# Row maxima that write the biased logits to SBUF, and a subtraction tile by tile in place

## The chip, the cores and the metric

The kernel runs on one core of one Trainium2 chip. The metric is the device time of one execution in microseconds (us); lower is better. The core has four compute engines that matter here, each with its own instruction queue: TensorE (PE in the profile; PEld is its weight load), VectorE (DVE), ScalarE (ACT) and GpSimd (POOL). SyncE (SP) only issues DMAs.

## The reference

x has shape (8, 200, 288, 128) in fp32: 8 batches of 57600 tokens of 128 channels. Cut to what matters:

```python
def _gn(v, G=32, eps=1e-5):              # per batch and group of 4 channels, over all tokens
    g = v.reshape(B_, H_, W_, G, C_ // G)
    m = jnp.mean(g, axis=(1, 2, 4), keepdims=True)
    s = jnp.var(g, axis=(1, 2, 4), keepdims=True)
    return ((g - m) / jnp.sqrt(s + eps)).reshape(v.shape)

pat_k = pattern @ Wk.T + bk
qry = jnp.einsum('bnld,ed->bnle', _gn(x), Wq) + bq
weight = jnp.einsum('kd,bnld->bnlk', pat_k, qry) / jnp.sqrt(128)
weight = jax.nn.softmax(weight, axis=3)                  # over K = 128
return x + jnp.einsum('bnlk,kd->bnld', weight, pattern)
```

Per token there are 128 logits, a softmax over them, a mix of 128 pattern rows, and an addition to x.

## The kernel before

A batch is cut into 50 chunks of 128 partitions x 9 tokens; a chunk gives 3 groups, and a group is 3 tiles of 128 tokens. One step handles one group, so a batch has 150 steps (STEPS) and the whole program 1200 (G). The normalization is folded into the weights: M_sb is the logit matrix scaled by the channels' inverse deviation, bias_sb the row that belongs to it. Both are made per batch, from bn_stats over the next batch's data (`pair_stats`, line 326), which VectorE issues one or two at a time among the steps of the batch before: STATS_FROM spreads 160 of them over steps 0 to 133. The first in a step stands between the maxima and the subtraction, a second one after the reciprocal. The last batch has none to make.

For a group g the work passes through the engines like this, each hand-over a semaphore:

- TensorE `turn_x` (L478): three transposes of x to PSUM xT_ps; ScalarE `evacuate_x` (L273) copies them to xT_sb.
- TensorE `logits` (L495): three fp32 products into logit_ps (two PSUM banks, BANKS = 2). Before it writes, it waits for the group two behind to be done with its bank.
- VectorE `largest` (L372): per tile one tensor_tensor_reduce, which adds bias_sb, writes the sum back to logit_ps and keeps the row's maximum in top (a second recorded instruction, DVE_READ_ACCUMULATOR2_ANT). Semaphore `maxed`.
- VectorE `shift` (L379): one TENSOR_TENSOR for the three tiles, logit_ps minus top, to shift_sb (RING = 3 buffers). Semaphore `shifted`. Before it writes, it waits for `logits_turned` of group g - 3.
- TensorE `turn_logits` (L503): three transposes of shift_sb into turn_ps; ScalarE `exponential` (L287) to prob_sb.
- TensorE `mix` (L510): three products with the pattern and a column of ones, so that the row sum comes along; VectorE `reciprocal` (L388); ScalarE `scale` (L280), three activations to y_sb.
- GpSimd (L260): one TENSOR_TENSOR of 128x384 adds y_sb to x in place, all in SBUF; every third one releases the store of a chunk, issued by ScalarE. SyncE reloads buffers.

The order on each engine is written out by hand. TensorE in step s: `turn_x(s)`, `logits(s-1)`, `turn_logits(s-3)`, `mix(s-4)`. ScalarE in step s: `evacuate_x(s)`, a store if due, `scale(s-5)`, `exponential(s-3)`. VectorE in the step of group g: wait for the logits of g, `largest(g)`, first statistics, `shift(g)`, `reciprocal(g-3)`, second statistics if there is one. Around steps 137 to 147 of a batch come the small instructions that close the statistics of the next one; the last of them on VectorE is `scale_rows` (L363), a TENSOR_SCALAR of A_sb (128x128, SBUF) by the per-partition scalar rstd into M_sb (SBUF), one per batch; and `bias` (L367) adds bias_c (SBUF) to a PSUM product into bias_sb.

Of the kernel before, what the change touches and what calls it, by code (L numbers as in the profile page):

```python
# [5 lines left out]
ALU = mybir.AluOpType  # L6
# [4 lines left out]
P = 128  # L11
TILES = 3
# [14 lines left out]
RING = 3  # L27
BANKS = 2
LOWEST = -3.0e38
# [14 lines left out]
def program(nc, x, pattern, Wq, bq, Wk, bk, out):  # L44
    B, H, W_, C = x.shape
    K = pattern.shape[0]
# [15 lines left out]
    with ExitStack() as ctx:  # L62
        def sb(name, shape, dt=F32):
            return ctx.enter_context(nc.sbuf_tensor(name, shape, dt))

        def sem(name):
            return ctx.enter_context(nc.semaphore(name))
# [4 lines left out]
        shift_sb = sb("shift_sb", [P, RING, TILES * K])  # L72
        top = sb("top", [P, RING, TILES])
# [16 lines left out]
        bias_sb = sb("bias_sb", [P, K])  # L90
# [13 lines left out]
        def banks(name):  # L104
            return ctx.enter_context(nc.psum_tensor(name, [P, BANKS, 512], F32))

        xT_ps = banks("xT_ps")
        logit_ps = banks("logit_ps")
# [7 lines left out]
        maxed = sem("maxed")  # L116
        shifted = sem("shifted")
        logits_turned = sem("logits_turned")
# [22 lines left out]
        def wait_group(eng, done, g):  # L141
            if g >= 0:
                eng.wait_ge(done, g + 1)
# [15 lines left out]
        def tile(ap, buf, t, width=P, step=P):  # L159
            return ap[:, buf, t * step:t * step + width]  # L160
# [146 lines left out]
        def _(dve):  # L307
# [59 lines left out]
                link(b, 9, dve.tensor_tensor(bias_sb[:, :], logit_ps[:, 0, SPARE:SPARE + K], bias_c[:, :], ALU.add))  # L367

            def largest(g):
                for t in range(TILES):  # L370
                    own = tile(logit_ps, g % BANKS, t)
                    last = dve.tensor_tensor_reduce(own, own, bias_sb[:, :], 1.0, LOWEST, ALU.add, ALU.max,  # L372
                                                    top[:, g % RING, t:t + 1])
                last.then_inc(maxed, 1)

            def shift(g):
                wait_group(dve, logits_turned, g - RING)
                dve.wait_ge(maxed, g + 1)
                dve.tensor_tensor(shift_sb[:, g % RING, :].rearrange("p (t k) -> p t k", t=TILES),  # L379
                                  logit_ps[:, g % BANKS, 0:TILES * K].rearrange("p (t k) -> p t k", t=TILES),  # L380
                                  top[:, g % RING, :].unsqueeze(2).broadcast_to((P, TILES, K)),
                                  ALU.subtract).then_inc(shifted, 1)

            def reciprocal(g):
                wait_group(dve, scaled, g - RING)
# [22 lines left out]
            for g in range(G):  # L408
                b, k = divmod(g, STEPS)
                due = stats_due(b, k)  # L410
                dve.wait_ge(logits_ready, g + 1)
                if k == 0 and b > 0:
                    bias(b)
                if k == MOMENTS_AT and b + 1 < B:
                    moments(b + 1)
                largest(g)
                for p, group in due[:1]:
                    pair_stats(b + 1, p, group)
                shift(g)
                if g >= RECIP_LAG:  # L420
                    reciprocal(g - RECIP_LAG)
                for p, group in due[1:]:
                    pair_stats(b + 1, p, group)
                if b + 1 < B:
                    if k == SUM_AT:
                        sum_of_means(b + 1)
                    if k == MEAN_AT:
                        deviations(b + 1)
                    if k == SQUARES_AT:
                        sum_of_squares(b + 1)  # L430
                    if k == SCALE_AT:
                        scale_rows(b + 1)
# [4 lines left out]
        def _(pe):  # L437
# [13 lines left out]
            def mean_product(b):  # L451
                pe.wait_ge(norm_dve, b * NORM_DVE + 1)
                pe.matmul(logit_ps[:, MEAN_AT % BANKS, SPARE:SPARE + NG], mean_w[:, :], mean_sum[:, :],  # L453
                          start=True, stop=True).then_inc(norm_pe, 1)

            def moment_products(b):
                pe.wait_ge(norm_dve, b * NORM_DVE + 5)
                for i in range(2):
                    last = pe.matmul(logit_ps[:, MOMENTS_AT % BANKS, SPARE + i:SPARE + i + 1],  # L459
                                     by_channel[:, i].rearrange("p g e -> p (g e)"),  # L460
                                     mean_w[:, 0:1], start=True, stop=True)
                last.then_inc(norm_pe, 1)

            def bias_product(b):
                pe.wait_ge(norm_dve, b * NORM_DVE + 8)
                pe.matmul(logit_ps[:, 0, SPARE:SPARE + K], neg_mean[:, :].broadcast_to((P, P)),  # L466
                          M_sb[:, b % 2, :], start=True, stop=True).then_inc(norm_pe, 1)
# [12 lines left out]

            def logits(g):
                b, k = divmod(g, STEPS)
                wait_group(pe, shifted, g - BANKS)
                if b + 1 < B:
                    if k == MEAN_AT:
                        mean_product(b + 1)
                    if k == MEAN_AT + BANKS:
                        pe.wait_ge(norm_dve, (b + 1) * NORM_DVE + 3)
                    if k == MOMENTS_AT:
                        moment_products(b + 1)  # L490
                if k == 0 and b > 0:
                    bias_product(b)
                pe.wait_ge(x_cols, g + 1)
                for t in range(TILES):
                    last = pe.matmul(tile(logit_ps, g % BANKS, t), tile(xT_sb, g % RING, t), M_sb[:, b % 2, :],  # L495
                                     start=True, stop=True)
                last.then_inc(logits_ready, 1)
# [20 lines left out]
            for s in range(G + MIX_LAG):  # L518
                if s < G:
                    turn_x(s)  # L520
                if 0 <= s - 1 < G:
                    logits(s - 1)
                if 0 <= s - TURN_LAG < G:
                    turn_logits(s - TURN_LAG)
                if 0 <= s - MIX_LAG < G:
                    mix(s - MIX_LAG)
# [26 lines left out]
```

## Time and profile before

| | before |
|---|---|
| device time, median of 3 runs | 2515.49 us (2514.18 to 2515.91) |
| the profiled execution, its own time | 2514.35 us |
| its span in the profile | 2512.5 us |
| PE busy | 2410.4 us (96%) |
| DVE busy | 2223.6 us (88%) |
| ACT busy | 2086.8 us (83%) |
| POOL busy | 1227.1 us (49%) |
| mean rate of all DMA | 265 GB/s |

Busy time is the union of an engine's instructions. A listing in order of time gives start and duration of each in us; instructions of one engine overlap at their ends, so what one costs its engine is the distance from its start to the next start. An arrow in square brackets tells how long the engine was idle before it and what ended that.

### The profile page before, as it was taken

The page shows a single profiled execution, that of the slowest core. Times are in us where ns is not written, and L with a number is a line of the kernel's source. Part 1 is how long each engine was busy: PE and PEld are TensorE (multiplying, and loading weights), DVE is VectorE, ACT ScalarE, POOL GpSimd, SP SyncE. Part 2 cuts the span into 40 slices and gives each one's busy share as a digit, 9 for nine tenths or more (in the row PEclk, how much of TensorE's full clock was granted, in tenths as well). Part 3 has the DMA queues.
Part 4 walks back from the last instruction along what each step waited for, and adds up shares of the span by engine and source line. Part 5 has one row for each costly group of instructions (what it writes and reads, how often), then busy time and mean ns, then how long its engine had stood idle before and what let it go on. Part 6 is the DMA issues. An engine that isn't in the chain of part 4 may idle for free.

```text
span 2512.5 us, 72695 instructions
## 1 busy us (share of the span) xinstructions
PE 2410.4 (96%) x21672; PEld 2407.3 (96%) x21672; DVE 2223.6 (88%) x10958; ACT 2086.8 (83%) x6001; POOL 1227.1 (49%) x1241
## 2 busy tenths in 40 slices
PE   0499999999999999999999999999999999999998
PEld 0499999999999999999999999999999999999998
DVE  6899998999989998999989999899998999877776
ACT  0288888888888888888888888888888888888887
POOL 0154545545555555455455454554555545545454
PEclk9999999999999999999999999999999999999999
DMA  9868886788868888688876888768886787534563
GB/s 391 340 232 296 307 288 245 252 299 299 295 223 275 296 299 294 214 286 299 296 274 222 302 297 292 258 240 298 305 289 233 265 297 270 199 134 171 190 208 125
DMA packets 162383, 665.52 MB, mean 265 GB/s; under 512 B 18256, under 2 KB 18640, under 8 KB 162000
## 3 DMA queue, kind: packets, MB, share of 16 engines
q1 hardware_dynamic: 103680, 424.72, 49.8%
q10 hardware_dynamic: 58320, 236.15, 24.5%
q8 instruction: 184, 3.01, 0.5%
q14 instruction: 199, 1.63, 0.2%
HBM read 424.87 MB, written 235.93 MB: 263 GB/s over the span
## 4 chain that ended last, share of the span: by engine, by line
PE 95%; DMA 2%; DVE 1%; SPq 1%; issue 0%; ACT 0%; POOLq 0%; POOL 0%; DVEq 0%; ACTq 0%
PE logit_ps L495 32%; PE mix_ps L510 32%; PE turn_ps L503 16%; PE xT_ps L478 16%; DMA slab<-in_x_dram 2%; DVE stats L326 1%; SPq L166 1%; PE logit_ps L459 0%; ACT y_sb L280 0%; PE logit_ps L466 0%; POOLq L62 0%; PE logit_ps L453 0%; POOL x_sb L260 0%; DVE logit_ps L372 0%; DVE shift_sb L379 0%
## 5 line engine op out<-in xcount | busy, mean ns | idle before, releaser
L260 POOL TENSOR_TENSOR x_sb<-x_sb,y_sb 128x384 f32<-128x384 f32 x960 | 962.4, 1003 | 917.0 <-ACT y_sb L280 916.4
L372 DVE CUSTOM_DVE_ANT_0 logit_ps<-logit_ps,bias_sb 128x128 f32<-128x128 f32 x3600 | 953.6, 321 | 216.4 <-PE logit_ps L495 198.7
L280 ACT ACTIVATE y_sb<-mix_ps,rsum 128x128 f32<-128x128 f32 x3600 | 1058.3, 365 | 41.4 <-DVE rsum L388 9.2
L495 PE MATMUL logit_ps<-M_sb,xT_sb 128*128 128x128 f32 x7200 | 1002.8, 275 | 1.8 <-DVE shift_sb L379 1.7
L510 PE MATMUL mix_ps<-pat_aug,prob_sb 128*128 128x129 f32 x7200 | 1001.2, 275 | 0.8 <-ACT prob_sb L287 0.8
L495 PEld LDWEIGHTS logit_ps<-M_sb,xT_sb 128*128 128x128 f32 x7200 | 899.7, 192 | 2.6 <-DVE shift_sb L379 2.2
L510 PEld LDWEIGHTS mix_ps<-pat_aug,prob_sb 128*128 128x128 f32 x7200 | 898.4, 192 | 1.4 <-issue 0.8
L273 ACT ACTIVATE xT_sb<-xT_ps 128x384 f32<-128x384 f32 x1200 | 588.5, 490 | 373.2 <-PE xT_ps L478 351.2
L379 DVE TENSOR_TENSOR shift_sb<-logit_ps,top 128x384 f32<-128x384 f32 x1200 | 656.0, 547 | 28.6 <-DVE top L372 0.9
L326 DVE BATCH_NORM_STATS2 stats<-slab 128x6 f32<-128x360 f32 x1280 | 662.0, 529 | 5.9 <-DMA slab<-in_x_dram 5.9
L287 ACT ACTIVATE prob_sb<-turn_ps 128x384 f32<-128x384 f32 x1200 | 599.7, 500 | 3.2 <-PE turn_ps L503 3.2
L503 PE MATMUL turn_ps<-ident,shift_sb 128*128 128x128 f32 x3600 | 589.1, 273 | 0.0
L372 DVE DVE_READ_ACCUMULATOR2_ANT top<- 128x1 f32 x3600 | 514.9, 143 | 0.0
L478 PE MATMUL xT_ps<-ident,x_sb 128*128 128x128 f32 x2880 | 471.3, 273 | 0.0
L503 PEld LDWEIGHTS turn_ps<-ident,shift_sb 128*128 128x128 f32 x3600 | 434.2, 141 | 0.0
L260 POOL TENSOR_TENSOR slab<-slab,y_sb 128x384 f32<-128x384 f32 x240 | 240.6, 1002 | 251.7 <-ACT y_sb L280 251.7
L478 PEld LDWEIGHTS xT_ps<-ident,x_sb 128*128 128x128 f32 x2880 | 346.9, 141 | 0.0
L388 DVE RECIPROCAL rsum<-mix_ps 128x3 f32<-128x3 f32 x1200 | 208.7, 174 | 3.3 <-PE mix_ps L510 2.3
L478 PE MATMUL xT_ps<-ident,slab 128*128 128x128 f32 x720 | 118.9, 275 | 0.5 <-DVE bias_sb L367 0.5
L478 PEld LDWEIGHTS xT_ps<-ident,slab 128*128 128x128 f32 x720 | 87.7, 143 | 0.7 <-DVE bias_sb L367 0.7
L453 PEld LDWEIGHTS logit_ps<-mean_sum,mean_w 128*128 128x128 f32 x16 | 2.6, 206 | 75.6 <-issue 75.6
L453 PE MATMUL logit_ps<-mean_sum,mean_w 128*128 128x32 f32 x16 | 2.8, 256 | 75.4 <-DVE mean_sum L342 75.4
(43 smaller groups left out, 72.4 us busy)
## 6 DMA issues: line engine op xcount, KB each, us to landing
slab<-in_x_dram SPq DMA_DIRECT2D x400, 576.0 KB, 6.5
x_sb<-in_x_dram SPq DMA_DIRECT2D x320, 576.0 KB, 4.9
out_dram<-x_sb ACTq DMA_DIRECT2D x320, 576.0 KB, 4.7
out_dram<-slab ACTq DMA_DIRECT2D x80, 576.0 KB, 3.1
Wk_sb<-in_L_conv_Wk_dram ACTq DMA_DIRECT2D x1, 64.0 KB, 4.3
pat_aug<-in_L_conv_pattern_dram ACTq DMA_DIRECT2D x1, 64.0 KB, 5.5
Wq_sb<-in_L_conv_Wq_dram ACTq DMA_DIRECT2D x1, 64.0 KB, 6.7
bq_sb<-in_L_conv_bq_dram ACTq DMA_DIRECT2D x1, 0.5 KB, 8.6
```

The costliest lines, as they stand in the source:

```text
L260: pool.tensor_tensor(group_columns(g), group_columns(g), y_sb[:, g % RING, :], ALU.add).then_inc(added, 1)
L273: act.activation(xT_sb[:, g % RING, :], xT_ps[:, g % BANKS, 0:TILES * P], ACT.Copy).then_inc(x_cols, 1)
L280: last = act.activation(tile(y_sb, g % RING, t), tile(mix_ps, g % BANKS, t, C, W1), ACT.Copy, scale=rsum[:, g % RING, t:t + 1])
L287: act.activation(prob_sb[:, g % RING, :], turn_ps[:, g % BANKS, 0:TILES * P], ACT.Exp).then_inc(probs, 1)
L326: done = dve.bn_stats(stats[:, group, p, :], view[:, :, :, group, :])
L372: last = dve.tensor_tensor_reduce(own, own, bias_sb[:, :], 1.0, LOWEST, ALU.add, ALU.max, top[:, g % RING, t:t + 1])
L379: dve.tensor_tensor(shift_sb[:, g % RING, :].rearrange("p (t k) -> p t k", t=TILES), logit_ps[:, g % BANKS, 0:TILES * K].rearrange("p (t k ...
L388: dve.reciprocal(rsum[:, g % RING, :], sums).then_inc(recips, 1)
L478: last = pe.transpose(tile(xT_ps, g % BANKS, t), x_now[:, t * C:(t + 1) * C], ident[:, :])
L495: last = pe.matmul(tile(logit_ps, g % BANKS, t), tile(xT_sb, g % RING, t), M_sb[:, b % 2, :], start=True, stop=True)
L503: last = pe.transpose(tile(turn_ps, g % BANKS, t), tile(shift_sb, g % RING, t), ident[:, :])
L510: last = pe.matmul(tile(mix_ps, g % BANKS, t, W1, W1), tile(prob_sb, g % RING, t), pat_aug[:, :], start=True, stop=True)
```

## The change

`largest` writes logits plus bias to shift_sb instead of back to logit_ps; the wait for `logits_turned` of group g - 3 moves from `shift` to the head of `largest`. `shift` subtracts in place in shift_sb, as three tensor_scalar instructions with the tile's column of top as per-partition scalar. TensorE's `logits` waits for `maxed` of group g - 2 instead of `shifted`.

```diff
             def largest(g):
-                for t in range(TILES):
-                    own = tile(logit_ps, g % BANKS, t)
-                    last = dve.tensor_tensor_reduce(own, own, bias_sb[:, :], 1.0, LOWEST, ALU.add, ALU.max,
+                wait_group(dve, logits_turned, g - RING)
+                for t in range(TILES):
+                    last = dve.tensor_tensor_reduce(tile(shift_sb, g % RING, t), tile(logit_ps, g % BANKS, t),
+                                                    bias_sb[:, :], 1.0, LOWEST, ALU.add, ALU.max,
                                                     top[:, g % RING, t:t + 1])
                 last.then_inc(maxed, 1)
 
             def shift(g):
-                wait_group(dve, logits_turned, g - RING)
                 dve.wait_ge(maxed, g + 1)
-                dve.tensor_tensor(shift_sb[:, g % RING, :].rearrange("p (t k) -> p t k", t=TILES),
-                                  logit_ps[:, g % BANKS, 0:TILES * K].rearrange("p (t k) -> p t k", t=TILES),
-                                  top[:, g % RING, :].unsqueeze(2).broadcast_to((P, TILES, K)),
-                                  ALU.subtract).then_inc(shifted, 1)
+                for t in range(TILES):
+                    own = tile(shift_sb, g % RING, t)
+                    last = dve.tensor_scalar(own, own, top[:, g % RING, t:t + 1], None, ALU.subtract)
+                last.then_inc(shifted, 1)
...
             def logits(g):
                 b, k = divmod(g, STEPS)
-                wait_group(pe, shifted, g - BANKS)
+                wait_group(pe, maxed, g - BANKS)
```

## Rows read from the trace of the kernel before

**Rows 1.** The page's first part: busy time of each engine

```profile
PE 2410.4 (96%) x21672; PEld 2407.3 (96%) x21672; DVE 2223.6 (88%) x10958; ACT 2086.8 (83%) x6001; POOL 1227.1 (49%) x1241
```

**Rows 2.** The page's fourth part: the chain that ended last, shares

```profile
PE 95%; DMA 2%; DVE 1%; SPq 1%; issue 0%; ACT 0%; POOLq 0%; POOL 0%; DVEq 0%; ACTq 0%
```

**Rows 3.** Stretches: PE, PEld, DVE, ACT, POOL busy, clock, DMA share, GB/s

```profile
1010.00:1265.00 255.00, 255.00 (x2302) 255.00 (x2301) 236.79 (x1175) 223.72 (x639) 128.30 (x128) 1.00 0.79 275
2210.00:2490.00 280.00, 280.00 (x2527) 280.00 (x2527) 210.64 (x1122) 234.95 (x702) 141.14 (x141) 1.00 0.49 169
```

**Rows 4.** The waits (us in total, times, longest), TensorE

```profile
PE logit_ps L495 <- DVE shift_sb L379: 1.7, 1, 1.7
```

**Rows 5.** The page's fifth part, costliest groups of instructions, and bias by form

```profile
L260 POOL TENSOR_TENSOR x_sb<-x_sb,y_sb 128x384 f32<-128x384 f32 x960 | 962.4, 1003 | 917.0 <-ACT y_sb L280 916.4
...
L367 DVE TENSOR_TENSOR bias_sb<-logit_ps,bias_c 128x128 f32<-128x128 f32 x8 | 2.3, 292 | 5.2 <-PE logit_ps L495 4.3 <-PE logit_ps L466 1.0
```

**Rows 6.** Timeline, fourth batch, a step with one statistics and the next

```profile
1039.56 0.30 DVE L372 CUSTOM_DVE_ANT_0 logit_ps<-logit_ps,bias_sb 128x128 f32<-128x128 f32 x1 [0.20 <-PE logit_ps L495]
...
1040.28 0.53 DVE L326 BATCH_NORM_STATS2 stats<-slab 128x6 f32<-128x360 f32 x1
...
1040.41 1.00 POOL L260 TENSOR_TENSOR slab<-slab,y_sb 128x384 f32<-128x384 f32 x1 [0.99 <-ACT y_sb L280]
...
1040.72 0.54 DVE L379 TENSOR_TENSOR shift_sb<-logit_ps,top 128x384 f32<-128x384 f32 x1
...
1041.18 0.17 DVE L388 RECIPROCAL rsum<-mix_ps 128x3 f32<-128x3 f32 x1
...
1041.56 0.30 DVE L372 CUSTOM_DVE_ANT_0 logit_ps<-logit_ps,bias_sb 128x128 f32<-128x128 f32 x1 [0.21 <-PE logit_ps L495]
...
1043.17 0.17 DVE L388 RECIPROCAL rsum<-mix_ps 128x3 f32<-128x3 f32 x1
...
1043.26 0.51 DVE L326 BATCH_NORM_STATS2 stats<-slab 128x6 f32<-128x360 f32 x1
1043.35 0.49 PE L503 MATMUL turn_ps<-ident,shift_sb 128*128 128x128 f32 x3
...
1043.68 0.28 DVE L372 CUSTOM_DVE_ANT_0 logit_ps<-logit_ps,bias_sb 128x128 f32<-128x128 f32 x1
```

**Rows 7.** Line 363, all eight: duration min/median/max in ns

```profile
L363 DVE TENSOR_SCALAR M_sb<-A_sb,rstd x8: 285/294/507, 97.5 to 2200.0; 128x128 f32<-128x128 f32 x8
```

**Rows 8.** Timeline, line 363 with GpSimd idle, then with GpSimd adding

```profile
97.47 0.28 DVE L363 TENSOR_SCALAR M_sb<-A_sb,rstd 128x128 f32<-128x128 f32 x1 [0.74 <-POOL rstd L245]
...
1598.90 1.00 POOL L260 TENSOR_TENSOR x_sb<-x_sb,y_sb 128x384 f32<-128x384 f32 x1 [1.12 <-ACT y_sb L280]
1598.92 0.56 DVE L379 TENSOR_TENSOR shift_sb<-logit_ps,top 128x384 f32<-128x384 f32 x1
...
1599.48 0.51 DVE L363 TENSOR_SCALAR M_sb<-A_sb,rstd 128x128 f32<-128x128 f32 x1
```

**Rows 9.** Timeline, start of the first batch, VectorE back to back

```profile
110.92 0.18 DVE L388 RECIPROCAL rsum<-mix_ps 128x3 f32<-128x3 f32 x1
...
111.13 0.88 ACT L280 ACTIVATE y_sb<-mix_ps,rsum 128x128 f32<-128x128 f32 x3 [0.44 <-DVE rsum L388]
...
112.09 1.02 POOL L260 TENSOR_TENSOR slab<-slab,y_sb 128x384 f32<-128x384 f32 x1 [14.73 <-ACT y_sb L280]
112.13 0.56 DVE L379 TENSOR_TENSOR shift_sb<-logit_ps,top 128x384 f32<-128x384 f32 x1
```

**Rows 10.** Timeline, last batch, no statistics

```profile
2301.95 0.17 DVE L388 RECIPROCAL rsum<-mix_ps 128x3 f32<-128x3 f32 x1
...
2302.51 0.30 DVE L372 CUSTOM_DVE_ANT_0 logit_ps<-logit_ps,bias_sb 128x128 f32<-128x128 f32 x1 [0.39 <-PE logit_ps L495]
...
2303.23 1.00 POOL L260 TENSOR_TENSOR x_sb<-x_sb,y_sb 128x384 f32<-128x384 f32 x1 [0.99 <-ACT y_sb L280]
...
2303.46 0.56 DVE L379 TENSOR_TENSOR shift_sb<-logit_ps,top 128x384 f32<-128x384 f32 x1
```

## The prediction

> **What bounds the kernel now.** I read the page's busy table first, then the chain that ended last, then two stretches of the steady state, then the waits. The busy table gives TensorE 96% of the span and VectorE 88% [rows 1]. The chain that ended last is 95% TensorE, its four lines in turn [rows 2]. In a stretch of the fourth batch TensorE is busy in 255.00 of 255.00 us and VectorE in 236.79; in the last batch, which makes no statistics, TensorE is busy in 280.00 of 280.00 us and VectorE in 210.64. The granted clock is 1.00 in both, the 2.4 GHz level [rows 3]. TensorE waited for the subtraction 1.7 us in all [rows 4]. So TensorE sets the end, and one step of one group takes 2.00 us of it: the first maximum of a group starts at 1039.56 and that of the next at 1041.56 [rows 6]. A faster VectorE can give nothing but those 1.7 us. The question is whether VectorE stays under 2.00 us a step, and how far.
>
> **VectorE's step now.** Most instructions overlap the tail of the one before by some 0.09 us, so the cost is start to start. In a step with one statistics instruction: three maxima with their accumulator reads from 1039.56 to 1040.28, statistics to 1040.72, shift to 1041.18, reciprocal 0.09 (in the step after, 1043.17 to 1043.26), together 1.70 us. VectorE then waits for the next logits, by about 0.2 to 0.3 us [rows 6]. A batch but the last has 134 steps with statistics and 160 such instructions, so 26 steps have a second one, 0.42 us after the reciprocal (1043.26 to 1043.68) [rows 6]. Mean: 1.70 + 26/134 x 0.42 = 1.78 us against 2.00. Seven batches have 938 steps with statistics; 7 x 16 + 150 = 262 steps have none.
>
> **What the change moves at no cost.** The maxima write 128x128 to SBUF and not to PSUM. No row has a maximum that writes SBUF. The nearest have PSUM and SBUF in and SBUF out: the bias addition, 292 ns alone [rows 5], beside 0.30 us for a maximum that waited [rows 6]. The difference is 0.01 us either way, and I take 0. The wait for the transposes of group g-3 moves ahead of the maxima. Behind it stand the maxima, statistics and reciprocal, but in TensorE's order those transposes stand ahead of the end of logits g+1, and the maxima of g wait for logits g: the group whose maxima start at 1039.56 has its transposes from 1043.35 for 0.49 us [rows 6], and the maxima three groups on start at 1039.56 + 3 x 2.00 = 1045.56, 1.7 us after them. Price 0; if VectorE lags, the distance grows. TensorE's logits now wait for the maxima of g-2 and no longer the subtraction. That removes at most the 1.7 us [rows 4], which fall in the filling of the pipeline. No DMA issue and no other queue moves.
>
> **What it adds.** One TENSOR_TENSOR of 128x384, 0.46 us start to start [rows 6], becomes three TENSOR_SCALARs of 128x128, SBUF to SBUF, with a per-partition scalar from SBUF. The kernel has the same form eight times, line 363: 285 ns at the least, median 294, longest 507 [rows 7]. Less the 0.09 us overlap that all neighbours show it is 0.20 start to start, bounded by 0.085 (the reciprocal of 3 elements, the least any instruction here takes) and 0.285 (no overlap). Taken: 3 x 0.20 = 0.60, so +0.14 a step (bounds -0.20 and +0.40). By that alone the mean is 1.92 us, still under 2.00, and the time would not change. The Trainium skill, "VectorE: DVE Perf Modes", states 58 cycles at 0.96 GHz plus the elements over the mode's factor for SBUF to SBUF (section "The TRN2 errata"), and a factor of 2 for this operation in fp32 (section "The perf-mode tier table"). That would be 127 ns each, an estimate, by which VectorE would even gain 0.08 us a step; the forecast below would become about 2960. No row here shows such an instruction behind another.
>
> **The term that decides.** The longest of the eight, 507 ns, started at 1599.48, while GpSimd's addition ran from 1598.90 to 1599.90, and ended at 1599.99, 0.09 us after that addition. The one with an idle GpSimd, at 97.47, took 0.285 us. The TENSOR_TENSOR at 1598.92 ran beside the same addition in 0.56 us, about the 0.54 of another step [rows 6, 8]. So this form of instruction, and not the one it replaces, seems to finish only after GpSimd's addition. (The other six lie near the median of 294 [rows 7], about as short as the one with GpSimd idle, so one row carries this.) The Trainium skill, "SBUF — State Buffer", section "Who interferes with whom", says that a VectorE instruction in a 2-port mode and a GpSimd instruction exclude each other for the whole instruction; the 507 ns agree with it.
> GpSimd adds once per step for 1.00 us (mean 1003 ns over the 960 of 1200 that add to x_sb) [rows 5], and now starts 0.31 us before the subtraction (1040.41 against 1040.72) [rows 6], and 0.23 before it without statistics (2303.23 against 2303.46) [rows 10]. So the first subtraction would be held at once. The question is where this settles, as GpSimd's addition itself waits for ScalarE's scaling, and that for the reciprocal. The start shows it, where VectorE runs back to back [rows 9]. Count from the start of the reciprocal, 110.92. Scaling starts 0.21 later, at 111.13, and GpSimd's addition at 112.09, +1.17. VectorE's shift starts at 112.13, +1.21, and reads its input later yet. With an addition of 1.00 us, GpSimd is done at +2.17, the first subtraction at +2.17 + 0.09 = +2.26, the other two at +2.66, and the next reciprocal starts 0.09 earlier, at +2.57. The lag doesn't heal, because each reciprocal releases the addition that holds the next subtraction. With a second statistics instruction the subtraction comes at +1.63, still inside the addition, and the period is the same 2.57: the extra 0.42 us is hidden.
> So with statistics the step goes from 2.00 to 2.57, 938 x 0.57 = 535 us.
> Without statistics the subtraction comes earlier. At TensorE's pace it is held: it starts 1.52 after the reciprocal (2301.95 to 2303.46), the addition 1.28 after (2303.23) [rows 10]. Back to back it starts 0.09 + 0.95 = +1.04 (0.95 from the first maximum to shift, 2302.51 to 2303.46), ahead of the addition at +1.17, which may then come between the three subtractions. If it does each time, the first subtraction takes to 1.24, the addition to 2.24, the second ends at 2.33, the third at 2.53, and the next reciprocal starts at 2.44, +0.44 a step; if never, VectorE falls back to TensorE's 2.00. Nothing here decides, so I take +0.2: 262 x 0.2 = 52 us; bounds 0 and 115.
> Sum, against the profiled execution's own 2514.35 us (its span 2512.5 and 1.85 around it; the median of the runs is 2515.49, 1.1 above): 2514 + 535 + 52 = 3101 us. Bounds of the same case: with 0.085 per subtraction the period is 2.34, 2514 + 319 + 0 = 2833; with 0.285 it is 2.74, 2514 + 694 + 115 = 3323.
>
> **Rivals.**
> 1. *VectorE wins the close race half the time.* The margin is 0.04 us [rows 9]. Let the three subtractions pass ahead of the addition in half of the steps with one statistics instruction. Such a step is 1.70 + 0.14 = 1.84. Mean over 134 steps: (54 x 1.84 + 80 x 2.57) / 134 = 2.28, so 2514 + 938 x 0.28 = 2777 us. For it: the margin. Against: the two-statistics steps put VectorE far behind the addition again, and an addition that gets between two subtractions costs as much.
> 2. *No slower (the other side).* Either the 507 ns were something else, or the subtractions pass first whenever VectorE is back to back. Then one-statistics steps take 1.84 and only the 26 others are held at 2.57: (108 x 1.84 + 26 x 2.57) / 134 = 1.98, under 2.00, TensorE stays the bound and the time is 2514 to 2520. It decides as soon as the mean is below 2.00. For it: only a single row shows a held instruction, and there is room for lateness, as the shift that starts at 1040.72 is wanted by the transposes of 1043.35 [rows 6]. Against: the row's end fits the addition's end to 0.09.
> 3. *No holding, but the three can't overlap.* 0.285 each: +0.40 a step, (108 x 2.10 + 26 x 2.52) / 134 = 2.18, 2514 + 938 x 0.18 = 2683 us.
>
> **How the numbers follow.** Forecast case 0.62, rival 1 0.17, rival 2 0.16, rival 3 0.05. The prediction is the forecast's 3101. The range 2560 to 3330 takes in its bounds and rivals 1 and 3, and leaves out rival 2 and the ends: about 0.8. Within 0.2% (5 us), about what a measurement of this kernel can tell from no change, holds 0.14 of rival 2; faster by more would need a TensorE that is not at 255.00 of 255.00, 0.01; slower 0.85.
>
> **What would show it.** In the changed kernel's profile: VectorE becomes the engine of the chain and TensorE's busy share falls to about 78%, waiting for the subtraction; the first TENSOR_SCALAR of a group lasts about 1 us and ends 0.09 after GpSimd's addition, the second and third some 0.3 with 0.20 between starts; the period with statistics is 2.57 and shorter in the last batch; maxima and statistics keep their durations. It is wrong if the first TENSOR_SCALAR ends before the addition that began ahead of it, or if the additions grow longer or start later in its place.

## The result and the profile after

The changed kernel took 2991.19 us, the median of 4 runs (2990.49 to 3009.93), against 2515.7 us before: a ratio of 1.1927, 95% interval 1.1854 to 1.1999. The prediction was 3101 us, with 2560 to 3330 as its range. The profiled run took 3009.93 us. Two more executions, which the interval takes in, took 3027.62 and 2990.49 us. Run again later, the same kernel took 3039.31 us (3035.21 to 3046.07), and the last experiment shows where its runs differ. The page of the changed kernel, first part and chain that ended last, against [rows 1, 2]:

```profile
PE 2643.7 (88%) x21672; PEld 2434.5 (81%) x21672; DVE 2935.3 (98%) x13358; ACT 1972.9 (66%) x6001; POOL 1271.1 (42%) x1241
...
DVE 71%; PE 15%; issue 10%; DMA 2%; SPq 1%; DVEq 1%; ACT 1%; ACTq 0%; POOLq 0%; POOL 0%
```

VectorE was 88% busy and is now 98%; it is 71% of the chain, where TensorE was 95%. TensorE's share fell to 88% and not to the 78% that was forecast: its busy time also grew, from 2410 to 2644 us, with the same number of matmuls. The busy times of `logits` and `turn_logits` by themselves are unchanged (1003 and 589 us), that of `mix` grew from 1001 to 1072. The other 162 of the 233 us are then less overlap between groups of matmuls, which now stand apart. Nor does TensorE wait for the subtraction, as was forecast (1.4 us in all), but for the exponential:

```profile
PE mix_ps L510 <- ACT prob_sb L287: 261.4, 952, 0.9
```

On ScalarE the exponential of a step stands behind the scaling, and the scaling waits for VectorE's reciprocal: ScalarE sat idle 908 us ahead of the scaling, where it was 41 before. So what arrives late is the reciprocal, which stands behind the subtractions on VectorE.

The costliest groups of instructions (busy us, mean ns of one, idle before):

```profile
L381 DVE TENSOR_SCALAR shift_sb<-shift_sb,top 128x128 f32<-128x128 f32 x3600 | 1567.0, 489 | 9.3
L260 POOL TENSOR_TENSOR x_sb<-x_sb,y_sb 128x384 f32<-128x384 f32 x960 | 996.3, 1038 | 1277.0 <-ACT y_sb L280 1277.0
...
L372 DVE CUSTOM_DVE_ANT_0 shift_sb<-logit_ps,bias_sb 128x128 f32<-128x128 f32 x3600 | 820.6, 275 | 25.9 <-PE logit_ps L495 23.0
...
L372 DVE DVE_READ_ACCUMULATOR2_ANT top<- 128x1 f32 x3600 | 285.7, 79 | 0.0
```

The same groups before, for VectorE:

```profile
L372 DVE CUSTOM_DVE_ANT_0 logit_ps<-logit_ps,bias_sb 128x128 f32<-128x128 f32 x3600 | 953.6, 321 | 216.4 <-PE logit_ps L495 198.7
...
L379 DVE TENSOR_TENSOR shift_sb<-logit_ps,top 128x384 f32<-128x384 f32 x1200 | 656.0, 547 | 28.6 <-DVE top L372 0.9
...
L372 DVE DVE_READ_ACCUMULATOR2_ANT top<- 128x1 f32 x3600 | 514.9, 143 | 0.0
```

Three subtractions cost VectorE 1567 us of busy time, where one TENSOR_TENSOR a step cost 656. Their mean is 489 ns against a least of 261. The maxima became shorter, which was not forecast: 275 ns where they were 321 before, and their accumulator reads 79 instead of 143. GpSimd's additions grew from 1003 to 1038 ns in the mean.

Stretches with the subtractions alone count the steps. The column after the length is VectorE's busy time in them and, in brackets, their number; three make a step. First a stretch with statistics, then the last batch without:

```profile
500.00:800.00 300.00, 161.76 (x361) 1.00 0.63 228
...
2700.00:2980.00 280.00, 157.97 (x419) 1.00 0.47 168
```

361 subtractions in 300 us are 120.3 steps, 2.49 us each (before: 2.00, forecast: 2.57). In the last batch 419 in 280 us are 139.7 steps, 2.00 us each, as before (forecast: 2.20). One step with statistics in order of time, put together from narrow stretches so that the three subtractions stand apart; to be read beside [rows 6, 9]:

```profile
1244.64 0.17 DVE L388 RECIPROCAL rsum<-mix_ps 128x3 f32<-128x3 f32 x1
1244.73 0.25 DVE L372 CUSTOM_DVE_ANT_0 shift_sb<-logit_ps,bias_sb 128x128 f32<-128x128 f32 x1
...
1244.90 0.88 ACT L280 ACTIVATE y_sb<-mix_ps,rsum 128x128 f32<-128x128 f32 x3 [0.82 <-DVE rsum L388]
...
1244.92 0.28 DVE L372 CUSTOM_DVE_ANT_0 shift_sb<-logit_ps,bias_sb 128x128 f32<-128x128 f32 x1
...
1245.34 0.53 DVE L326 BATCH_NORM_STATS2 stats<-slab 128x6 f32<-128x360 f32 x1
...
1245.78 0.27 DVE L381 TENSOR_SCALAR shift_sb<-shift_sb,top 128x128 f32<-128x128 f32 x1
...
1245.86 1.05 POOL L260 TENSOR_TENSOR slab<-slab,y_sb 128x384 f32<-128x384 f32 x1 [1.43 <-ACT y_sb L280]
...
1245.97 1.03 DVE L381 TENSOR_SCALAR shift_sb<-shift_sb,top 128x128 f32<-128x128 f32 x1
...
1246.92 0.28 DVE L381 TENSOR_SCALAR shift_sb<-shift_sb,top 128x128 f32<-128x128 f32 x1
...
1247.11 0.17 DVE L388 RECIPROCAL rsum<-mix_ps 128x3 f32<-128x3 f32 x1
```

The reciprocal at 1244.64 releases ScalarE's scaling, and that releases GpSimd's addition at 1245.86, 1.22 us later (1.17 in [rows 9]). VectorE's first subtraction starts at 1245.78, 0.08 ahead of the addition, and takes 0.27. The second, at 1245.97, takes 1.03: it ends at 1247.00, and the addition at 1245.86 + 1.05 = 1246.91. The third takes 0.28, and the next reciprocal starts at 1247.11: a period of 2.47 us. That reciprocal releases the addition that will hold the next group's second subtraction. Over the whole trace 1099 of the 3600 subtractions last over 350 ns. Every one of them ends 0.08 to 0.09 us after an instruction of GpSimd ended, and no subtraction begins and ends inside an addition. A step with two statistics instructions:

```profile
1264.42 0.17 DVE L388 RECIPROCAL rsum<-mix_ps 128x3 f32<-128x3 f32 x1
1264.51 0.50 DVE L326 BATCH_NORM_STATS2 stats<-slab 128x6 f32<-128x360 f32 x1
...
1265.64 1.00 POOL L260 TENSOR_TENSOR slab<-slab,y_sb 128x384 f32<-128x384 f32 x1 [1.42 <-ACT y_sb L280]
...
1265.99 1.11 DVE L381 TENSOR_SCALAR shift_sb<-shift_sb,top 128x128 f32<-128x128 f32 x3
...
1267.03 0.17 DVE L388 RECIPROCAL rsum<-mix_ps 128x3 f32<-128x3 f32 x1
```

Here the second statistics put the subtractions at 1265.99, 0.35 us into the addition, so the first is held. From reciprocal to reciprocal it is 1267.03 - 1264.42 = 2.61 us. Mean of both kinds: (108 x 2.47 + 26 x 2.61) / 134 = 2.50, the 2.49 of the stretch. Counted over the trace, from first subtraction to first subtraction, the 938 steps with statistics take 472 us more than before. The 262 others take 21 us more, 19 of them in the 112 steps at the ends of the first seven batches (0.17 us each) and 2 in the last batch. The start and the end make up the rest of the 496 us by which the profiled run is longer.

### The profile page after: what moved, and what is told of

It is laid out like the page before. It is cut to its first block, busy times and chain, and to the rows that moved or that the text cites. A ratio compares the mean times of both kernels' runs of the same rounds, so it can differ in the third digit from the quotient of the medians.

```text
span 3008.1 us, 75067 instructions
## 1 busy us (share of the span) xinstructions
PE 2643.7 (88%) x21672; PEld 2434.5 (81%) x21672; DVE 2935.3 (98%) x13358; ACT 1972.9 (66%) x6001; POOL 1271.1 (42%) x1241
## 4 chain that ended last, share of the span: by engine, by line
DVE 71%; PE 15%; issue 10%; DMA 2%; SPq 1%; DVEq 1%; ACT 1%; ACTq 0%; POOLq 0%; POOL 0%
DVE shift_sb L381 42%; DVE shift_sb L372 19%; DVE stats L326 6%; PE mix_ps L510 5%; PE logit_ps L495 5%; DVE rsum L388 3%; PE xT_ps L478 2%; PE turn_ps L503 2%; DMA slab<-in_x_dram 2%; SPq L166 1%; DVE top L372 1%; DVEq L143 1%; ACT y_sb L280 0%; ACT prob_sb L287 0%; PE logit_ps L459 0%
## 5 line engine op out<-in xcount | busy, mean ns | idle before, releaser
L381 DVE TENSOR_SCALAR shift_sb<-shift_sb,top 128x128 f32<-128x128 f32 x3600 | 1567.0, 489 | 9.3
L260 POOL TENSOR_TENSOR x_sb<-x_sb,y_sb 128x384 f32<-128x384 f32 x960 | 996.3, 1038 | 1277.0 <-ACT y_sb L280 1277.0
L510 PE MATMUL mix_ps<-pat_aug,prob_sb 128*128 128x129 f32 x7200 | 1072.4, 285 | 261.4 <-ACT prob_sb L287 261.4
L372 DVE CUSTOM_DVE_ANT_0 shift_sb<-logit_ps,bias_sb 128x128 f32<-128x128 f32 x3600 | 820.6, 275 | 25.9 <-PE logit_ps L495 23.0
L273 ACT ACTIVATE xT_sb<-xT_ps 128x384 f32<-128x384 f32 x1200 | 607.7, 506 | 116.1 <-PE xT_ps L478 115.5
L326 DVE BATCH_NORM_STATS2 stats<-slab 128x6 f32<-128x360 f32 x1280 | 654.8, 523 | 6.3 <-DMA slab<-in_x_dram 6.3
L260 POOL TENSOR_TENSOR slab<-slab,y_sb 128x384 f32<-128x384 f32 x240 | 250.4, 1043 | 344.7 <-ACT y_sb L280 344.7
L372 DVE DVE_READ_ACCUMULATOR2_ANT top<- 128x1 f32 x3600 | 285.7, 79 | 0.0
```

The lines of the kernel that those rows point to most:

```text
L260: pool.tensor_tensor(group_columns(g), group_columns(g), y_sb[:, g % RING, :], ALU.add).then_inc(added, 1)
L273: act.activation(xT_sb[:, g % RING, :], xT_ps[:, g % BANKS, 0:TILES * P], ACT.Copy).then_inc(x_cols, 1)
L326: done = dve.bn_stats(stats[:, group, p, :], view[:, :, :, group, :])
L372: last = dve.tensor_tensor_reduce(tile(shift_sb, g % RING, t), tile(logit_ps, g % BANKS, t), bias_sb[:, :], 1.0, LOWEST, ALU.add, ALU.max, ...
L381: last = dve.tensor_scalar(own, own, top[:, g % RING, t:t + 1], None, ALU.subtract)
L510: last = pe.matmul(tile(mix_ps, g % BANKS, t, W1, W1), tile(prob_sb, g % RING, t), pat_aug[:, :], start=True, stop=True)
```

## The experiments

Theory: a tensor_scalar from SBUF to SBUF finishes only after a running addition of GpSimd, and the reciprocal behind the subtractions keeps the two in step. First rival: three short instructions are simply too many for VectorE. Further ones stand with each run.

### Take the addition away, or shorten it

GpSimd's addition over 1, 192 or 288 of its 384 columns; nothing else differs from the changed kernel. (The second run's label says 288 by mistake: that kernel adds 192 columns, as its expectation says.)

```diff
-                pool.tensor_tensor(group_columns(g), group_columns(g), y_sb[:, g % RING, :],
-                                   ALU.add).then_inc(added, 1)
+                pool.tensor_tensor(group_columns(g)[:, 0:N], group_columns(g)[:, 0:N],
+                                   y_sb[:, g % RING, 0:N], ALU.add).then_inc(added, 1)
```

> The changed kernel, but GpSimd's addition covers 1 of its 384 columns (the rest of the addition is left out, so the output is not the reference's). Holding theory: the subtractions are held only while GpSimd adds, so all 3600 last about 0.27 us, VectorE needs 0.09 + 3 x 0.21 + 0.44 + 3 x 0.20 = 1.76 us a step plus 0.08 for second statistics, TensorE is the bound again, 2515 us. Rival (three short instructions are too many for VectorE, whatever GpSimd does): stays near 2990 us.

Measured: 2514.77 us, ratio to before 0.9995 (0.9986 to 1.0004). Line 381 with min/median/max in ns, and the addition's line:

```profile
L381 DVE TENSOR_SCALAR shift_sb<-shift_sb,top x3600: 264/280/991, 107.3 to 2504.5; 128x128 f32<-128x128 f32 x190
```

```profile
L260 POOL TENSOR_TENSOR x_sb<-x_sb,y_sb x960: 184/191/313, 173.2 to 2509.8; 128x1 f32<-128x1 f32 x192
```

The median subtraction takes 280 ns and the whole slowdown is gone, with all instructions of VectorE in place. Only 7 of the 3600 last over 350 ns, counted over the trace. Each of them ends 0.08 us after a TENSOR_TENSOR of line 241, one of GpSimd's instructions for the statistics, which stayed. The first rival falls: with three subtractions VectorE still fits into TensorE's 2.00 us.

> The changed kernel, but GpSimd's addition covers 192 of 384 columns, about 0.5 us (half of the addition is left out). Holding theory: a held subtraction ends 0.084 us after the addition, so holds shrink to at most 0.6 us. Back to back the addition would end at 1.65 us after the reciprocal, the held second subtraction at 1.73, the third at 1.93, period 1.84, with a second statistics instruction 2.27, mean 1.92, below TensorE's 2.00: 2515 to 2560 us. Rival (an extra cost per step that does not depend on the addition's length): near 2990 us.

Measured: 2609.47 us, ratio 1.037 (1.0354 to 1.0385), above the expected 2515 to 2560. The addition's line of the page, then the subtractions in a stretch with statistics:

```profile
L260 POOL TENSOR_TENSOR x_sb<-x_sb,y_sb 128x192 f32<-128x192 f32 x960 | 600.4, 626 | 1351.5 <-ACT y_sb L280 1351.5
```

```profile
500.00:700.00 200.00, 89.47 (x286) 1.00 0.80 280
```

The addition takes 0.63 us and not 0.5, as it has a fixed part (0.19 us for one column), and that is what the expectation missed. 286 subtractions in 200 us are 2.10 us a step.

> The changed kernel, with GpSimd's addition over 288 of its 384 columns (a quarter of the addition is left out). Holding theory: by 195 ns for 1 column and 1003 for 384, 288 take 0.80 us, 0.20 less than all, and each held step shortens by those 0.20: the mean step with statistics goes from 2.50 to 2.30 us, 2514 + 938 x 0.30 = 2795 us, up to 2830 with steps without statistics. With 192 columns it was 2609. Rival (no dependence on the length beyond a threshold): near 2990 us or near 2610.

Measured: 2814.37 us, ratio 1.1181 (1.1162 to 1.12), expected 2795 to 2830. The same stretch:

```profile
500.00:700.00 200.00, 99.28 (x262) 1.00 0.73 250
```

That is 2.29 us a step. With 192, 288 and 384 columns the addition takes 0.63, 0.83 and 1.04 us in the mean, and the step 2.10, 2.29 and 2.49: each 0.2 us of addition adds 0.2 us to the step. What the hold costs follows the length of the addition.

### What is it in the subtraction?

The kernel before, with only its one subtraction replaced by three that read PSUM:

```diff
-                dve.tensor_tensor(shift_sb..., logit_ps..., top..., ALU.subtract).then_inc(shifted, 1)
+                for t in range(TILES):
+                    last = dve.tensor_scalar(tile(shift_sb, g % RING, t), tile(logit_ps, g % BANKS, t),
+                                             top[:, g % RING, t:t + 1], None, ALU.subtract)
+                last.then_inc(shifted, 1)
```

> The kernel before, with only its one subtraction replaced by three tensor_scalar instructions that read PSUM and write SBUF; maxima write PSUM as before. Holding theory, if it needs source and destination in SBUF: none lasts over 0.4 us. By the 352 ns of the one such instruction with a PSUM source and a scalar, less 0.09, it is 0.26 each, +0.33 us a step, mean 2.11: about 2620 us (2515 to 2700). Rival (the per-partition scalar from SBUF is what is held): subtractions near 1 us and 2900 us or more.

Measured: 2591.45 us, ratio 1.03 (1.0284 to 1.0315). The subtractions' line, and one step in order of time:

```profile
L380 DVE TENSOR_SCALAR shift_sb<-logit_ps,top x3600: 321/340/353, 107.1 to 2580.3; 128x128 f32<-128x128 f32 x190
```

```profile
1001.28 0.18 DVE L388 RECIPROCAL rsum<-mix_ps 128x3 f32<-128x3 f32 x1
...
1002.50 0.86 DVE L380 TENSOR_SCALAR shift_sb<-logit_ps,top 128x128 f32<-128x128 f32 x3
1002.51 1.00 POOL L260 TENSOR_TENSOR x_sb<-x_sb,y_sb 128x384 f32<-128x384 f32 x1 [0.99 <-ACT y_sb L280]
...
1003.27 0.17 DVE L388 RECIPROCAL rsum<-mix_ps 128x3 f32<-128x3 f32 x1
```

None of 3600 lasts over 353 ns, though the addition at 1002.51 starts 0.01 us after the subtractions and runs beside them. Over the trace 2471 of the 3600 begin and end inside an addition, which in the changed kernel none does. So neither the form alone nor its scalar in SBUF is held; what makes the difference for this form is that the source lies in SBUF. Reading SBUF is not enough for every form: the statistics instruction reads 360 columns of it, and in the kernel before 736 of the 1280 run beside an addition for over 0.3 us, and none lasts over 547 ns. The 3% here are another matter: from PSUM the three take 1003.27 - 1002.50 = 0.77 us, 0.31 more than the one they replace. From reciprocal to reciprocal it is 1003.27 - 1001.28 = 1.99, with nothing spare for second statistics. Expected were 2620 us from +0.33 us a step, and it is +0.31.

The changed kernel, with its three subtractions made one TENSOR_TENSOR, both inputs in SBUF:

```diff
-                for t in range(TILES):
-                    own = tile(shift_sb, g % RING, t)
-                    last = dve.tensor_scalar(own, own, top[:, g % RING, t:t + 1], None, ALU.subtract)
-                last.then_inc(shifted, 1)
+                own = shift_sb[:, g % RING, :].rearrange("p (t k) -> p t k", t=TILES)
+                dve.tensor_tensor(own, own, top[:, g % RING, :].unsqueeze(2).broadcast_to((P, TILES, K)),
+                                  ALU.subtract).then_inc(shifted, 1)
```

> The changed kernel, but the three subtractions are one TENSOR_TENSOR again, now with both inputs in SBUF. If only the tensor_scalar form is held by GpSimd: it lasts 0.54 us always and the time is 2515 us. If a second SBUF input is held as well (the Trainium skill, SBUF - State Buffer, Who interferes with whom, says so): a good part of them lasts up to 1.4 us and the time is 2515 to 2850 us. In both cases the maxima stay at 0.28 us with accumulator reads of 0.08, if it is writing SBUF instead of PSUM that shortened them from 0.33 and 0.14.

Measured: 2557.95 us, ratio 1.0166 (1.0149 to 1.0183). The subtraction, and the two lines of the addition:

```profile
L380 DVE TENSOR_TENSOR shift_sb<-shift_sb,top x1200: 529/559/1405, 107.0 to 2546.9; 128x384 f32<-128x384 f32 x172
```

```profile
L260 POOL TENSOR_TENSOR x_sb<-x_sb,y_sb x960: 986/1027/1430, 173.1 to 2552.4; 128x384 f32<-128x384 f32 x192
L260 POOL TENSOR_TENSOR slab<-slab,y_sb x240: 994/1320/1405, 113.3 to 2315.7; 128x384 f32<-128x384 f32 x120
```

One with both inputs in SBUF is held too, up to 1405 ns, while the median is 559. And it works both ways: the additions, 1003 ns in the mean before [rows 5], now last up to 1430. The Trainium skill, "SBUF — State Buffer", section "Who interferes with whom", says that a tensor_scalar can contend with GpSimd, and that a tensor_tensor does by its second SBUF input; the longest times here, 1405 and 1430 ns, agree. It costs far less than the three did. I put that down to two things that were not tested apart: one instruction can be held only once (509 of the 1200 last over 600 ns), and either engine may come first.

### GpSimd's addition in three parts

```diff
+                for t in range(TILES):
+                    part = group_columns(g)[:, t * C:(t + 1) * C]
+                    last = pool.tensor_tensor(part, part, tile(y_sb, g % RING, t), ALU.add)
+                last.then_inc(added, 1)
```

> The changed kernel, with GpSimd's addition as three of 128x128. One of 1 column took 195 ns and one of 384 1003, so one of 128 should take some 0.46 us (an estimate), together 1.4. If a waiting subtraction gets in as soon as one addition ends, a hold lasts at most 0.46 + 0.084 us, two of the three subtractions are held, and the period stays near 2.4 to 2.5: 2850 to 3000 us, with no subtraction over 0.8. If GpSimd's three run through ahead of the waiting VectorE, subtractions last up to 1.5 us and the time is 3200 us or more.

Measured: 2739.65 us, ratio 1.0882 (1.0864 to 1.09), better than the 2850 expected. The subtractions' line (383 here) and a step:

```profile
L383 DVE TENSOR_SCALAR shift_sb<-shift_sb,top x3600: 259/477/894, 107.5 to 2727.3; 128x128 f32<-128x128 f32 x190
```

```profile
1032.98 1.07 DVE L383 TENSOR_SCALAR shift_sb<-shift_sb,top 128x128 f32<-128x128 f32 x3
1033.06 1.33 POOL L262 TENSOR_TENSOR x_sb<-x_sb,y_sb 128x128 f32<-128x128 f32 x3 [1.23 <-ACT y_sb L282]
...
1033.98 0.17 DVE L390 RECIPROCAL rsum<-mix_ps 128x3 f32<-128x3 f32 x1
```

The median subtraction is now 477 ns, about one part of an addition (469 ns in the mean). In this step three subtractions take 1.07 us, while the three additions take 1.33. Over the trace 2302 subtractions last over 350 ns, about two a step. So VectorE gets in between two additions of GpSimd, and a hold ends with the one instruction that runs. Shorter instructions on GpSimd make shorter holds, though GpSimd itself is busy for 1617 us instead of 1271. Seven subtractions last 700 ns or more, the longest 894, where none over 0.8 us was expected.

### Move the reciprocal: the coupling

The changed kernel, all instructions kept, with the reciprocal ahead of the subtractions:

```diff
-                shift(g)
                 if g >= RECIP_LAG:
                     reciprocal(g - RECIP_LAG)
+                shift(g)
```

> The changed kernel, with the reciprocal of g-3 ahead of the three subtractions and not behind them. Nothing is left out and the same instructions run. Holding theory: the reciprocal releases the scaling and so the addition 1.22 us later, by when the subtractions (0.09 to 0.69 us after it) are done; the addition ends 2.22 after it, the next subtraction starts at 2.09 at TensorE's pace and takes 0.27 anyway. Hardly any is held, TensorE is the bound: 2515 to 2560 us. Rival (VectorE is overloaded by the instructions themselves, or GpSimd holds wherever its addition falls): 2900 us or more.

Measured: 2530.1 us, ratio 1.005 (1.0034 to 1.0067). Two steps, and the chain that ended last:

```profile
1033.52 1.00 POOL L260 TENSOR_TENSOR slab<-slab,y_sb 128x384 f32<-128x384 f32 x1 [1.13 <-ACT y_sb L280]
...
1034.03 0.16 DVE L388 RECIPROCAL rsum<-mix_ps 128x3 f32<-128x3 f32 x1
...
1034.11 0.89 DVE L381 TENSOR_SCALAR shift_sb<-shift_sb,top 128x128 f32<-128x128 f32 x3
...
1035.37 1.00 POOL L260 TENSOR_TENSOR slab<-slab,y_sb 128x384 f32<-128x384 f32 x1 [0.86 <-ACT y_sb L280]
...
1035.99 0.16 DVE L388 RECIPROCAL rsum<-mix_ps 128x3 f32<-128x3 f32 x1
```

```profile
PE 92%; DVE 4%; DMA 2%; SPq 1%; issue 1%; POOLq 0%; POOL 0%; ACT 0%; DVEq 0%; ACTq 0%
```

The reciprocal at 1034.03 releases the addition of 1035.37, and the subtractions of 1034.11 end at 1035.00, before it. The three take 0.89 us, some 0.2 more than when not held: the addition of the period before (1033.52 to 1034.52) still runs when the first starts. Over the trace 973 of the 3600 last over 350 ns, among them the first of each of the 938 steps with statistics, so the expectation's "hardly any is held" was wrong, though its time came out. But the holds are shorter: the mean subtraction takes 348 ns instead of 489, and VectorE has that much to spare. TensorE is 92% of the chain again. Of the 476 us that the change lost, 461 are back by the order of two instructions on one engine. That shows the coupling: not the holding as such cost 476 us, but that the instruction which releases the addition stood behind those that the addition holds.

The same order with one TENSOR_TENSOR in SBUF:

> The changed kernel with the reciprocal ahead of the subtraction and one TENSOR_TENSOR with both inputs in SBUF instead of three tensor_scalar. It ends 0.55 us after the reciprocal starts, the addition starts 1.22 after it, and VectorE needs 0.63 + 0.44 + 0.09 + 0.46 = 1.62 us a step. Holding theory: hardly held, TensorE is the bound, 2515 to 2525 us, less than the 2530 of the three subtractions in that place. If a TENSOR_TENSOR in SBUF costs by itself rather than by holding: near the 2558 us that it took in the changed kernel's order.

Measured: 2514.28 us, ratio 0.9994 (0.9985 to 1.0003), no difference from the kernel before. The subtraction's line:

```profile
L380 DVE TENSOR_TENSOR shift_sb<-shift_sb,top x1200: 519/908/1384, 108.8 to 2505.8; 128x384 f32<-128x384 f32 x172
```

Its median is 908 ns, longer than in the 2558 us kernel, so the text of the expectation, "hardly held", was wrong. The addition of the period before holds most of them, but VectorE has the time to spare. Nothing tried beats the kernel before; TensorE bounds it, and this change takes no work from TensorE.

### The maxima's place, alone

The kernel before, with the maxima written to a spare SBUF tile. The subtraction reads the logits in PSUM, so the bias is missing from the output.

```diff
-                    last = dve.tensor_tensor_reduce(own, own, bias_sb[:, :], 1.0, LOWEST, ALU.add, ALU.max,
+                    last = dve.tensor_tensor_reduce(spare_sb[:, t * K:(t + 1) * K], own, bias_sb[:, :], 1.0, LOWEST,
+                                                    ALU.add, ALU.max,
```

> The kernel before, with only the place that the maxima write changed, from logit_ps to a spare SBUF tile; the subtraction reads the logits in PSUM, without the bias (which is left out of the output, not of the maxima). If the place of writing is what shortened the maxima: 0.28 us each with accumulator reads of 0.08, 0.21 start to start instead of 0.25, as in the changed kernel, TensorE stays the bound, 2515 us. If it was something else in the changed kernel (the wait moved, the logits' earlier start): 0.32 and 0.14 as before. The single subtraction stays at 0.54 us in both.

Measured: 2516.29 us, ratio 1.0001 (0.9992 to 1.001). VectorE's groups (busy us, mean ns, idle before):

```profile
L373 DVE CUSTOM_DVE_ANT_0 spare_sb<-logit_ps,bias_sb 128x128 f32<-128x128 f32 x3600 | 853.1, 287 | 319.0 <-PE logit_ps L497 315.6
...
L381 DVE TENSOR_TENSOR shift_sb<-logit_ps,top 128x384 f32<-128x384 f32 x1200 | 653.7, 545 | 28.2 <-DVE top L373 0.9
L373 DVE DVE_READ_ACCUMULATOR2_ANT top<- 128x1 f32 x3600 | 299.2, 83 | 0.1
```

287 ns and 83 ns, against 321 and 143 before, from the place of writing alone. VectorE idles 319 us ahead of its maxima instead of 216, and the time does not move: VectorE was not the bound.

### The early reuse of PSUM, and the spread of the changed kernel

```diff
-                wait_group(pe, maxed, g - BANKS)
+                wait_group(pe, shifted, g - BANKS)
```

> The changed kernel, with TensorE's logits waiting for the subtraction of g-2 again and not for the maxima. Both theories: VectorE is back to back and the logits of the next group are ready ahead of it either way, so no difference from the changed kernel, 2991 us within 15. If reusing the PSUM early had saved time, it would be slower than that.

> The changed kernel itself again, as its profiled run (3010 us) and its other three (2990 to 2991) differ by 0.6%, and the kernel in which the logits wait for the subtraction took 3052. Expected: 2991 within 20 us, so that the 52 us of that kernel stand clear of it. If it falls at 3050, the early reuse of PSUM saves nothing.

Measured: 3052.2 us (3050.46 to 3052.53) with the old wait, and 3039.31 us for the changed kernel again. Subtractions counted in a stretch with statistics and in the last batch, first with the old wait, then the changed kernel again:

```profile
500.00:800.00 300.00, 161.47 (x362) 1.00 0.62 225
2740.00:2980.00 240.00, 151.31 (x336) 1.00 0.45 164
```

```profile
500.00:800.00 300.00, 161.44 (x361) 1.00 0.62 227
2730.00:2980.00 250.00, 149.14 (x358) 1.00 0.46 167
```

With statistics the step is 2.49 us in both, as in the first profile. The last batch differs: 2.14 us a step with the old wait, 2.10 in the changed kernel again, 2.00 in its first profile. So the spread of the changed kernel lies in the steps without statistics: between its two profiles the steps with statistics differ by 1 us in all (2340 and 2339), the others by 27 (553 and 580). Counted over 261 such steps, none of the three subtractions is held in 108 (first profile) and 63 (later one), the third alone in 71 and 132: no order of addition and subtractions settles there.

All four runs with the old wait lie above all eleven of the changed kernel (2990.49 to 3046.07), by 13 us from median to median against the later ones and by 61 against the first. With the old wait TensorE's logits waited 6.0 us in all for the subtraction. But the two kernels ran at different times and, for the later runs, on different chips, and the changed kernel differs by 48 us from one time to the other. Whether the early reuse saves those 13 us stays open, and so does whether the chip has a part in the 48. Both expectations of 2991 missed.

## Why the prediction was right, and where a step missed

**The bound.** Right. TensorE bound the kernel and VectorE had 0.2 us a step to spare; three subtractions alone didn't use it up (2514.77 us with an addition of one column). What the prediction expected to see of it missed: TensorE's share is 88% and not 78%, and it waits for the exponential, through the late reciprocal, and not for the subtraction.

**The subtraction's own cost.** Forecast 0.20 us each start to start. Measured 1245.97 - 1245.78 = 0.19 and 1247.11 - 1246.92 = 0.19 where not held, so rival 3 with its 0.285 falls. The estimate of 127 ns, worked out from the Trainium skill, "VectorE: DVE Perf Modes", section "The TRN2 errata", is not what this case shows: the trace has 190 ns, and the measurement decides.

**The hold.** Right, from one row of 507 ns: the held subtraction ends 0.09 us after the addition (1247.00 against 1246.91), as in [rows 8]. The columns and the PSUM source show it from two sides, and the moved reciprocal shows what makes it costly. The prediction took the six other rows of line 363, near 294 ns, for instructions that met no hold. Each of them began inside an addition, as here:

```profile
397.62 1.00 POOL L260 TENSOR_TENSOR x_sb<-x_sb,y_sb 128x384 f32<-128x384 f32 x1 [0.91 <-ACT y_sb L280]
...
398.41 0.29 DVE L363 TENSOR_SCALAR M_sb<-A_sb,rstd 128x128 f32<-128x128 f32 x1
```

It starts 0.21 us before that addition ends at 398.62 and ends 0.08 after it, which is about when it would have ended anyway. So the six fit the hold, but could not show it.

**The settling.** Right in kind, 2.57 forecast against 2.49. The forecast had the first subtraction held; in steps with one statistics instruction it is the second. The term that missed is the maxima's "I take 0": writing to SBUF makes the three 0.61 us instead of 0.72 (1244.73 to 1245.34; before 1039.56 to 1040.28), and the first subtraction slips in ahead of the addition, by 0.08. So the 2nd is held and only one comes after: 0.20 less. Against that the addition starts 0.05 later than in [rows 9] and takes 0.05 longer than 1.00, neither of which was forecast. That gives 2.57 - 0.20 + 0.10 = 2.47, and it is luck that half of the miss was made good. That the shorter maxima tip the order is worked out from these rows, not tested alone. Over the whole trace the second alone is held in 787 of 1200 groups and the first alone in 211. Of the 756 steps with one statistics instruction it is the second alone in 745; in all 182 with two it is the first alone, as was forecast. So VectorE won not half of the close races that rival 1 spoke of but nearly all. Rival 1 was still wrong on what that brings: all three subtractions don't pass, as the addition gets in behind the first.

**The additions.** They grew by 35 ns in the mean, which the prediction named as a sign of being wrong if it came in place of the hold. It came beside it, as GpSimd can be held too: the experiment with one TENSOR_TENSOR in SBUF shows additions of up to 1430 ns.

**Second statistics.** Forecast as hidden at the same 2.57. Measured 2.61 against 2.47, so 0.14 of the 0.42 us shows.

**Steps without statistics.** Forecast +0.20, bounds 0 and 0.44. Measured +0.08 in the profiled run, +0.17 at the ends of the first seven batches and +0.02 in the last batch: 21 us instead of 52. In the later profile it is 49 us. The +0.2 was a choice between two bounds, and that a run came near it is luck.

**The sum.** 2514 + 535 + 52 forecast; 2514 + 472 + 21, and 2 at the ends, measured. 63 of the 91 us lie in the period with statistics. Two small readings of the prediction are 0.01 off (1.70 should be 1.71, and 1.52 should be 1.51), which changes nothing.

**The wait moved ahead and the early reuse.** Both priced at 0. In the changed kernel's profile the maxima wait 23.0 us in all for their logits, and no wait for the transposes of group g - 3 shows, so the moved wait cost nothing. With the old wait for the logits the time was 13 to 61 us longer, and how much of that the early reuse saves stays open.

## What to carry to other kernels

Before a VectorE instruction is made SBUF to SBUF, look at what GpSimd does at that time: a single row of the same form that overlaps a GpSimd instruction can already tell that it will be held. A hold is harmless where the engine has time to spare, and expensive where the held engine also releases the instruction that holds it; then ask which instruction stands behind the held one, and put the releasing one first.

## What the runs showed that was not expected

Maxima that write SBUF take 287 ns and their accumulator reads 83, against 321 and 143 with PSUM. Neither engine keeps the other out over several of its own instructions: the waiting one gets in between two of them, VectorE between two additions and GpSimd between two subtractions. And the same program differed by up to 1.9% (2990 to 3046 us) when its two engines contend, in steps where the order between them doesn't settle. The kernel before stayed within 0.1% (2515.05 to 2516.89) over the 21 runs beside the later ones; at another time one of its runs took 2524.41 us, at a mean granted clock of 0.989.
